# Layer-1 recurrence: moving the residual add to VectorE, gating between the scans, and another entry

## The edit

The identity matmuls (`carry`) go. The accumulator holds only what a half-layer adds, and VectorE adds it to the centred h in SBUF (`add_phase`, `add_hidden`); ScalarE squares from SBUF. VectorE also adds the two rows of a scan's result, so `phase` is one matmul where it was two. The two scans of a step have the gating of the other chain's feed-forward (`hidden`) between and behind them, and its down projection now stands ahead of `phase`. In the entry, small bias matmuls, the bias row and the first linear tile move to other places, mostly behind the point where the chains start; a linear tile is worked one step later. The output uses more banks, and its order with the last additions is another.

```diff
-                act.wait_ge(C[x]["hc_done"], n + 1)
-                h = PS[:, ACC[x], 0:SEQ]
-                if n % 2 == 0:
-                    nc.scalar.activation(hsq[:, x, :], h, ACT.Square, bias=cbias[:, n // 2:n // 2 + 1]).then_inc(C[x]["sqr_done"], 1)
-                    nc.scalar.activation(hcs[:, x, :], h, ACT.Identity, bias=cbias[:, n // 2:n // 2 + 1]).then_inc(C[x]["hcs_done"], 1)
-                else:
-                    nc.scalar.activation(hsq[:, x, :], h, ACT.Square).then_inc(C[x]["sqr_done"], 1)
-                    nc.scalar.activation(hcs[:, x, :], h, ACT.Copy).then_inc(C[x]["hcs_done"], 1)
+                if n == 0:
+                    act.wait_ge(C[x]["hc_done"], 1)
+                    nc.scalar.activation(hcs[:, x, :], PS[:, ACC[x], 0:SEQ], ACT.Identity, bias=cbias[:, 0:1]).then_inc(C[x]["hcs_done"], 1)
+                act.wait_ge(C[x]["hcs_done"], n + 1)
+                nc.scalar.activation(hsq[:, x, :], hcs[:, x, :], ACT.Square).then_inc(C[x]["sqr_done"], 1)
...
                 square_l1(first, t - first)
                 square_l1(1 - first, t - 1 + first)
                 half_silu(first, (t - first) // 2)
+                if t == 1:
+                    act.wait_ge(S["b1_ready"], 1)
                 hidden_act(1 - first, (t - 1 + first) // 2)
+                if t == 1:
+                    act.wait_ge(S["bt_mm"], 1)
+                    nc.scalar.activation(bias_o[:], PS[:, LIN, :], ACT.Copy).then_inc(S["bt_ready"], 1)
+                    nc.scalar.activation(wout[:], wout[:], ACT.Copy, scale=blp[:, 1:2]).then_inc(S["bt_ready"], 1)
+            square_l1(1, 2 * DEPTH - 1)
             square_l1(0, 2 * DEPTH)
-            square_l1(1, 2 * DEPTH - 1)
             hidden_act(1, DEPTH - 1)
             square_l1(1, 2 * DEPTH)
...
                         tile_statistics(2 * q - 9)
+                        if q == 6:
+                            statistics(0, 4)
                     elif last and q == 7:
...
                     elif last and q == 8:
                         mask_linear(2)
+                        center_columns()
                     elif last and q == 9:
-                        for j in range(4):
-                            normalize2(j)
+                        normalize2(0)
+                        normalize2(1)
...
+            def phase_scan(x, l, r):
+                if r == 0:
+                    dve.wait_ge(C[x]["phase_step"], 6 * l + 2)
+                nc.vector.tensor_tensor_scan(hu[:, x, r, :], geo[:, 8, l:l + 1].to_broadcast([128, SEQ]), hx[:, x, r, :], geo[:, 9 + r, l:l + 1], ALU.mult, ALU.add).then_inc(C[x]["phase_step"], 1)
+
+            def phase_rows(x, l):
+                dve.wait_ge(C[x]["phase_step"], 6 * l + 4)
                 nc.vector.tensor_tensor(hx[:, x], hu[:, x], trig[:, :, l, :], ALU.mult).then_inc(C[x]["phase_step"], 1)
+                dve.wait_ge(C[x]["phase_step"], 6 * l + 5)
+                nc.vector.tensor_tensor(hx[:, x, 0, :], hx[:, x, 0, :], hx[:, x, 1, :], ALU.add).then_inc(C[x]["phase_step"], 1)
+
+            def add_phase(x, l):
+                dve.wait_ge(C[x]["hc_done"], 2 * l + 2)
+                nc.vector.tensor_tensor(hcs[:, x, :], hcs[:, x, :], PS[:, ACC[x], 0:SEQ], ALU.add).then_inc(C[x]["hcs_done"], 1)
+
+            def add_hidden(x, l):
+                dve.wait_ge(C[x]["hc_done"], 2 * l + 3)
+                nc.vector.scalar_tensor_tensor(out=hcs[:, x, :], in0=PS[:, ACC[x], 0:SEQ], scalar=cbias[:, l + 1:l + 2], in1=hcs[:, x, :], op0=ALU.add, op1=ALU.add).then_inc(C[x]["hcs_done"], 1)
...
-            center_columns()
+            normalize2(2)
+            normalize2(3)
             y_sum(e, CT - 1)
             gated(e, CT - 1)
             low_y(e, CT - 1)
+            dve.wait_ge(S["b1_mm"], 1)
+            nc.vector.tensor_scalar(cbias[:], PS[:, VAR, 16:17 + DEPTH], 0.0, None, ALU.add).then_inc(S["b1_added"], 1)
             mean_square(e)
...
+            var_eps(0, 0)
+            normalize2(4)
+            normalize2(5)
+            normed(0, 0)
+            add_out(1, e, 3)
+            dve.wait_ge(S["o_added"], 4 * e + 4)
+            tile_statistics(7)
+            statistics(6, 8)
+            dve.wait_ge(S["r_ready"], 1)
+            dve.wait_ge(S["trig_loaded"], 32)
+            phase_z(0, 0)
+            normalize2(6)
+            normalize2(7)
+            phase_scan(0, 0, 0)
+            phase_scan(0, 0, 1)
+            phase_rows(0, 0)
+            add_phase(0, 0)
             dve.wait_ge(S["b1_mm"], 2)
...
-            dve.wait_ge(S["o_added"], 4 * e + 4)
-            tile_statistics(7)
-            statistics(6, 8)
-            normed(0, 0)
-            normalize2(6)
-            normalize2(7)
-            dve.wait_ge(S["r_ready"], 1)
-            dve.wait_ge(S["trig_loaded"], 32)
-            phase_z(0, 0)
-            phase_scans(0, 0)
             for t in range(1, 2 * DEPTH):
                 p, m = t % 2, 1 - t % 2
                 var_eps(p, t - p)
                 var_eps(m, t - m)
-                add_linear(t - 1)
+                if t >= 2:
+                    add_linear(t - 2)
                 normed(p, t - p)
                 normed(m, t - m)
                 phase_z(p, (t - p) // 2)
-                phase_scans(p, (t - p) // 2)
+                phase_scan(p, (t - p) // 2, 0)
                 hidden(m, (t - m) // 2, 0)
+                phase_scan(p, (t - p) // 2, 1)
                 hidden(m, (t - m) // 2, 1)
+                phase_rows(p, (t - p) // 2)
+                add_hidden(m, (t - m) // 2)
+                add_phase(p, (t - p) // 2)
+            var_eps(1, 2 * DEPTH - 1)
             var_eps(0, 2 * DEPTH)
-            var_eps(1, 2 * DEPTH - 1)
-            add_linear(TT - 1)
+            add_linear(TT - 2)
+            normed(1, 2 * DEPTH - 1)
             normed(0, 2 * DEPTH)
-            normed(1, 2 * DEPTH - 1)
-            add_output(0, 2)
             hidden(1, DEPTH - 1, 0)
             hidden(1, DEPTH - 1, 1)
+            add_hidden(1, DEPTH - 1)
+            add_output(0, 2)
+            var_eps(1, 2 * DEPTH)
+            add_linear(TT - 1)
             add_output(2, 4)
-            var_eps(1, 2 * DEPTH)
             normed(1, 2 * DEPTH)
             add_output(4, TT)
...
-            def carry(x, n):
-                pe.wait_ge(C[x]["n_done"], n + 1)
-                mm(PS[:, ACC[x], 0:SEQ], ident[:], hcs[:, x, :], start=True, stop=False, skip_group_check=True)
-
             def phase(x, l):
-                pe.wait_ge(C[x]["phase_step"], 5 * l + 5)
-                pe.wait_ge(S["scaled"], DEPTH + l + 1)
-                for r in range(2):
-                    a = mm(PS[:, ACC[x], 0:SEQ], csc[:, l, :], hx[:, x, r, :], start=False, stop=r == 1, skip_group_check=True)
-                a.then_inc(C[x]["hc_done"], 1)
+                pe.wait_ge(C[x]["phase_step"], 6 * l + 6)
+                pe.wait_ge(S["scaled"], l + 1)
+                mm(PS[:, ACC[x], 0:SEQ], csc[:, l, :], hx[:, x, 0, :], start=True, stop=True, skip_group_check=True).then_inc(C[x]["hc_done"], 1)
...
-                               start=False, stop=f == 1, skip_group_check=True)
+                               start=f == 0, stop=f == 1, skip_group_check=True)
...
-                        pe.wait_ge(S["out_ready"], i - 1)
+                    if i >= 6:
+                        pe.wait_ge(S["out_ready"], i - 5)
...
             out_product(e, CT - 2)
-            out_product(e, CT - 1, range(2))
-            square_sums(e, last=True)
-            out_product(e, CT - 1, range(2, 4))
-            pe.wait_ge(S["ms_ready"], PAIRS)
-            pe.wait_ge(S["w_loaded"], 80)
             pe.wait_ge(S["cmat_ready"], 1)
-            for l in range(DEPTH):
-                for f in range(2):
-                    a = mm(PS[:, VAR, 8 + 2 * l + f:9 + 2 * l + f], w1_all[0:64, l, f * 128:(f + 1) * 128], lpar_all[0:64, l, 8:9], start=True, stop=True, skip_group_check=True)
-            a.then_inc(S["b1_mm"], 1)
             mm(PS[:, VAR, 16:17], cmat[:], blp[:, 0:1], start=True, stop=True, skip_group_check=True)
             for l in range(DEPTH):
                 a = mm(PS[:, VAR, 17 + l:18 + l], cmat[:], lpar_all[:, l, 9:10], start=True, stop=True, skip_group_check=True)
             a.then_inc(S["b1_mm"], 1)
+            out_product(e, CT - 1, range(2))
+            pe.wait_ge(S["b1_added"], 1)
+            square_sums(e, last=True)
+            out_product(e, CT - 1, range(2, 4))
...
-            pe.wait_ge(S["b1_added"], 2)
+            pe.wait_ge(S["ms_ready"], PAIRS)
             variance(0, 0)
-            pe.wait_ge(S["o_added"], 4 * e + 2)
-            pe.wait_ge(S["l1_masked"], 2)
-            linear(0, (0,))
             spread(0, 0)
             xn2_transposes(4)
-            linear(0, (1,))
             xn2_transposes(5)
+            pe.wait_ge(S["w_loaded"], 80)
+            pe.wait_ge(C[0]["ve_done"], 1)
+            for l in range(DEPTH):
+                for f in range(2):
```

(124 more changed lines are left out.)

## What the kernel has to compute

```python
h = einsum('blv,dv->bld', x, Win) + bin                 # 512 -> 64
for each of 4 layers:
    y = silu(layernorm(h, l1w, l1b))
    y = sconv(y, p, lc)                                 # a geometric filter with a complex ratio p, real part
    h = h + y * scl
    y = layernorm(h, l2w, l2b)
    y = silu(einsum('bld,fd->blf', y, w1) + b1)         # 64 -> 256
    h = h + einsum('blf,df->bld', y, w2) + b2
h = layernorm(h, lnl_w, lnl_b)
x = x + einsum('bld,vd->blv', h, Wout) + bout + x @ (W * mask).T
```

## The kernel as it stood

| what | value |
|---|---|
| time, median of 3 | 1843.5 us (1841.2 to 1844.33) |
| the profiled execution: time, span | 1843.79 us, 1842.0 us |
| busy over the span: PE, DVE, ACT, POOL | 1803.3, 1337.7, 1168.5, 768.0 us |
| 1714.0 to 1740.4 us (entry): PE, DVE busy; granted clock | 24.44, 13.17 us; 0.94 |
| 1740.4 to 1817.9 us (seven steps): PE, DVE busy; granted clock | 71.01, 43.66 us; 1.00 |
| 1817.9 to 1842.0 us (tail): PE, DVE busy; granted clock | 15.07, 8.66 us; 0.78 |

### One profiled run, no edit

One profiled execution on the slowest core, in us unless ns is written; L12 is line 12 of the kernel. 1 busy time (PEld: TensorE's weight loads), 2 busy tenths in 40 slices (PEclk: granted clock), 3 DMA queues, 4 the chain that ended last, 5 costly groups with the idle time before them and its releaser, 6 DMA issues.

```text
span 1842.0 us, 26732 instructions
## 1 busy us (share of the span) xinstructions
PE 1803.3 (98%) x9518; PEld 1405.9 (76%) x9518; DVE 1337.7 (73%) x1841; ACT 1168.5 (63%) x2414; POOL 768.0 (42%) x692
## 2 busy tenths in 40 slices
PE   6999999999999999999999999999999999999997
PEld 5788887777777777787777777777777777777653
DVE  6476447697869776977697768777877787778654
ACT  3353447677667766867586768676867676666442
POOL 4611233455235624553364346434643363323222
PEclk9999999999999999999999999999999999999998
DMA  4244542344244423442343244333533443233001
GB/s 140 69 123 123 147 134 92 126 132 143 69 132 132 143 75 121 154 121 86 115 155 115 87 126 150 108 102 116 166 95 101 126 156 97 92 115 114 29 1 46
DMA packets 172645, 206.02 MB, mean 112 GB/s; under 512 B 11617, under 2 KB 116449, under 8 KB 172386
## 3 DMA queue, kind: packets, MB, share of 16 engines
q1 hardware_dynamic: 172514, 204.32, 35.3%
HBM read 200.35 MB, written 3.93 MB: 111 GB/s over the span
## 4 chain that ended last, share of the span: by engine, by line
PE 94%; DVE 3%; issue 1%; ACT 1%; DMA 0%; SPq 0%; POOL 0%; DVEq 0%; POOLq 0%; ACTq 0%
PE PS L1363 25%; PE PS L1373 18%; PE PS L1419 18%; PE PS L1406 10%; PE PS L1334 8%; PE PS L1345 4%; PE PS L1384 3%; PE PS L1508 2%; PE PS L1394 1%; DVE acc L1032 1%; PE PS L1430 1%; PE PS L1525 1%; DMA xb_raw<-up_wT_in 0%; PE PS L1536 0%; PE PS L1530 0%
## 5 line engine op out<-in xcount | busy, mean ns | idle before, releaser
L1032 DVE SCALAR_TENSOR_TENSOR acc<-PS,par_all,acc 128x510 f32<-128x510 f32 (+2 forms) x480 | 356.0, 742 | 193.8 <-ACT acc L665 189.5
L685 ACT ACTIVATE E<-csb,bias_t 128x256 f32<-128x256 f32 (+1 forms) x1024 | 381.2, 449 | 83.8 <-PE PS L1406 82.1
L352 POOL TENSOR_TENSOR wo_lo<-wo_raw,wo_hi 128x512 fp32r<-128x512 f32 x128 | 165.2, 1291 | 482.8 <-ACT wo_hi L709 482.8
L1047 DVE TENSOR_TENSOR E<-E,cbm 128x768 f32<-128x768 f32 x256 | 293.7, 1158 | 0.0
L1363 PE MATMUL PS<-xn_hi,wx_hi 128*128 128x512 f32 x640 | 266.3, 416 | 3.5 <-DVE acc L1032 3.5
L1363 PE MATMUL PS<-xn_lo,wx_hi 128*128 128x512 f32 x640 | 251.4, 393 | 0.0
L1363 PE MATMUL PS<-xn_hi,wx_lo 128*128 128x512 f32 x640 | 250.5, 391 | 0.0
L370 POOL TENSOR_TENSOR sqsum<-sqsum,sq 128x512 f32<-128x512 f32 x112 | 150.8, 1346 | 184.3 <-ACT sq L704 184.3
L1373 PE MATMUL PS<-xn_hi,wg_hi 128*128 128x512 f32 x512 | 210.1, 410 | 0.0
L1419 PE MATMUL PS<-wo_hi,yn_hi 128*128 128x512 f32 x512 | 202.6, 396 | 0.8 <-DVE yn_lo L1066 0.8
L1373 PE MATMUL PS<-xn_hi,wg_lo 128*128 128x512 f32 x512 | 200.3, 391 | 0.0
(11 more groups left out here) (179 smaller groups left out, 3345.8 us busy)
## 6 DMA issues: line engine op xcount, KB each, us to landing
csb<-cs_rows SPq DMA_DIRECT2D x128, 768.0 KB, 5.1
wo_raw<-out_wT_in SPq DMA_DIRECT2D x128, 256.0 KB, 2.7
wx_raw<-in_wT_in SPq DMA_DIRECT2D x80, 256.0 KB, 2.9
wg_raw<-in_wT_in SPq DMA_DIRECT2D x64, 256.0 KB, 2.9
xb_raw<-gate_wT_in SPq DMA_DIRECT2D x28, 256.0 KB, 3.0
xb_raw<-up_wT_in SPq DMA_DIRECT2D x28, 256.0 KB, 3.3
dw_raw<-down_wT_in SPq DMA_DIRECT2D x28, 256.0 KB, 2.7
out<-total SPq DMA_DIRECT2D x8, 256.0 KB, 2.1
```

The source lines that it names most:

```text
L352: nc.gpsimd.tensor_tensor(lo, value, hi.bitcast(F32), ALU.subtract).then_inc(done, 1)
L685: a = nc.scalar.activation(E[:, c % 2, b, h, ROWS[s]], csb[:, c % 2, h, b, ROWS[s]], ACT.Exp, bias=bias_t[:, 4 * (d % 2) + 2 * b + s, GH * ...
L1032: nc.vector.scalar_tensor_tensor(out=dst, in0=by_batch(PS[:, BX, :])[:, :, 0:SEQ - k], scalar=tap_par(d, t, 3 - k), in1=dst, op0=ALU.mult, ...
L1047: nc.vector.tensor_tensor(E[:, c % 2, b], E[:, c % 2, b], m, ALU.mult).then_inc(S["sc_done"], 1)
```

## On the chip

New time over old: 1.0018, so close to no change.

The changed kernel is slower: 1846.42 us median of 20 runs (1844.39 to 1848.54) against 1843.22 us (1840.86 to 1845.35) for the kernel before, a ratio of 1.0018 (95% interval 1.0012 to 1.0024). The profiled executions have spans of 1845.5 and 1842.0 us.

A forecast was written before the change was run, and what follows sets the result against it. TensorE bounds the seven steps before the change, the latency round through VectorE after it. Steps -2.6, entry -3.6, step 1 +2.1 and tail -3.3 sum to -7.4 us, so 1836 us, taken as 1836.5; range 1831.5 to 1842.

The forecast's parts named there:

- Steady step: Seven loop steps: without identity matmuls the VectorE round sets 10.7 us instead of 11.07, saving 0.37 a step, 2.6 in seven.
- The warned-of other side: Loop steps: longer in-order VectorE queue makes each round about 12 us, costing 6.5 us in seven; 1845 us, no separate chance.
- Tail: After the loop: a linear tile fills TensorE's wait for the gating and output additions overlap more; 3.3 us earlier.
- Entry: Before the loop: w1 bias matmuls leave the path, bias row and first linear pieces move out; first variance 3.6 us earlier.
- Step 1: First loop step: grows by about 2.1 us, its down projection standing behind the bias row and three linear pieces.

## Review

### Why the prediction was wrong

The main cause: with the linear pieces and the bias row taken out of the entry, TensorE's granted clock falls to its lower level there and again in step 1 of the loop (0.53 from 1726 to 1737 us and 0.54 from 1743 to 1758 us, 1.00 in both before), and TensorE's matmuls on the chain in these stretches take up to twice as long (three linear pieces 5.01 us in step 1, 2.84 in a later step). Three linear pieces worked a second time in the entry, their sums thrown away, held the clock at 1.00 there and shortened it from 26.74 to 22.44 us; with a fourth in step 1 the kernel took 0.9982 of the kernel before (0.9971 to 0.9993), the change as it stands 1.0018 (1.0012 to 1.0024). Of the changed kernel and its six variants: in the three without the repeated pieces in the entry the clock fell there, at 1724.4 to 1727.9 us; of the four with them it held through the entry in three, and fell for 3.5 us, at 1731.4 us, in one. For the entry the cause is so shown; in step 1 the clock fell in every one of the seven, for a shorter time where more work was put in or ahead of it, and no run held it up throughout.

Point by point, the forecast of 1836.5 us against the traces. For the round of a step, the entry and the tail it gives a result without the working; for the entry the rows that it names, 1.87 and two times 1.05 us, add up to 3.97 and not to its 3.6.

- **Steady step, 0.37 us less, 2.6 in seven: the mechanism right.** With the identity matmuls gone the round through VectorE sets the step, 10.44 us where 10.7 was forecast and 11.07 stood before. Steps 2 to 7 take 63.43 instead of 66.46 us, 3.03 less in six steps. The warned-of other side, a VectorE round of 12 us, did not come.
- **Tail, 3.3 us less: the mechanism right, measured 2.22.** The linear tile in the wait kept the output matmuls short, 1.99 us for eight instead of 3.79; a part came back, as the clock is 0.75 from 1826 to 1832 us.
- **Entry, 3.6 us less: here it failed.** The forecast let the w1 bias matmuls leave the path and the bias row and the first linear pieces move into step 1; it priced the moved work at its durations and took the gaps that it left as free. They cost the clock: the entry took 26.74 us against 26.84. With the clock held at 1.00 by the repeated pieces it takes 22.44 us, 4.4 less than before. Some 1.6 us of these 4.4 were not in the forecast: the kernel before had a stretch at the lower clock of its own in the entry, behind one-column bias matmuls (clock 0.57 from 1722 to 1726 us), in which 32 projections took 4.16 us, and 2.57 in the changed kernel. The other 2.8 us or so, an estimate, stand against the 3.6 of the forecast.
- **Step 1, 2.1 us more: the same error, mis-sized by 5 us; measured 7.11.** It was summed at full-clock durations. With the bias row moved off its path, and the entry filled, step 1 still took 15.72 us, with the matmuls of a 10.44 us step and about 1.1 us more; with dense matmuls right ahead of it the same step took 12.46. At least these 3.26 us, of one profiled execution each, are thus clock. What the order on the queue (down projection behind bias row, copy and linear pieces) costs at full clock was not measured free of the clock; the row's move bought 2.46 us in the unfilled kernel. An estimate from rows: spreads, up projection, bias row and three linear pieces took 2.11, 2.08, 3.71 and 5.01 us in step 1, and 1.26, 1.13, 2.10 and 2.84 us where the clock was 1.00; that is 5.6 us of the 7.11 for the clock, and 1.5 for the queue, where the forecast had 2.1.
- **VectorE's centring of the weights, moved forward by the change, at nothing in the forecast:** the last low part of the first layer's output, where the entry begins, comes 1.49 us later, and putting VectorE's old order back alone gives it all back (the kernel then took 1.0005 of the kernel before, 0.9995 to 1.0014); 0.6 us of it is the order (23.17 us up to that mark in the one kernel with the new order and the clock at 1.00, against 22.55), the rest went with a stretch at half clock around 1706 to 1710 us.

The granted clock was in the table that the forecast was made from (0.94, 1.00, 0.78 by stage), and the forecast did use it for the tail, where filling a wait would raise it. It did not ask the same of the stage from which the filling was taken. The Trainium skill, in "TensorE: Matmul & The Clock Gate", section "Loop structure matters more than you think", says that the loop nest decides whether matmuls stay at the full clock. The entry is no loop, but the clocks of 1.00 and 0.53 in the same stretch of it, with the work ordered otherwise, agree.

### What to carry to other kernels

Work that fills TensorE's waits can be worth more than its duration: before taking it out of a stage, look at the granted clock of that stage by windows, and price what stays behind at both levels. Here the stages of short dependent steps with narrow matmuls were the ones that lost it, and it may pay to leave there whatever dense work is free to move. Filling has its limit: with six pieces worked twice step 1 came down to 12.46 us, but the clock fell in step 2 instead, and the kernel was no faster than with three (0.9995 and 0.9993 of the kernel before). When a trace shows a stage longer though no instruction was added, compare the same instruction's duration in another stage first.

### What the runs showed of the hardware

The clock fell without a long stop: ahead of its first fall in the changed kernel's entry TensorE waited 1.16 us, did four matmuls of two columns, and waited 1.98 us. The filled kernels changed both the waits and the share of narrow matmuls. But waits are not needed: in the kernel before TensorE had no wait from 1714.8 us on, did 26 matmuls of one column from 1718.6 to 1721.7 us, and the clock fell at 1722.1 us. With three linear pieces worked twice in the entry and the bias row moved, it fell at 1731.4 us, right behind 16 matmuls of one column.

The place of a fall is not fixed by the program. The kernel with three linear pieces worked twice in the entry, and the one with the bias row moved besides, have the same instructions on TensorE up to the first step; the first kept its clock until 1741 us, the second lost it at 1731.4. The runs of one kernel spread too, 1837.34 to 1843.7 us with pieces worked twice in the entry and in step 1; that the place of the falls makes this spread was not shown, as one execution of each kernel was profiled. A single profiled execution tells the mechanism, and the medians the size. The Trainium skill ("TensorE: Matmul & The Clock Gate", section "Part 1: The HAM clock gate") says that the monitor runs freely and does not start with the kernel, so that the point of change shifts between runs. The two traces are consistent with that; they do not show the cause.
